# Comparison and weighting of an attention stage, issued as one operation or tile by tile

### What is the reference?

```python
qi = q[tgt]
kj = k[src] + e
vj = v[src] + e
alpha = jnp.sum(qi * kj, axis=-1) / math.sqrt(C)
amax = jax.ops.segment_max(alpha, tgt, num_segments=n)
ex = jnp.exp(alpha - amax[tgt])
den = jax.ops.segment_sum(ex, tgt, num_segments=n)
a = ex / (den[tgt] + 1e-08)
agg = jax.ops.segment_sum(a[:, :, None] * vj, tgt, num_segments=n)
```

### What does the change do?

The one comparison over 8 tiles becomes eight, one for each tile; so does the one multiplication of the features by their weights. What is computed, the order of the parts and the semaphores stay; the last of the eight raises the semaphore.

```diff
-                            dve.tensor_tensor(same[:, s], dst_row[:, s], bcast_last(dst_col[:, bass.ds(un.n * PER, PER)], P),
-                                              ALU.is_equal).then_inc(same_made, 1)
+                            for t in range(PER):
+                                mm = dve.tensor_tensor(same[:, s, t, :], dst_row[:, s, t, :],
+                                                       dst_col[:, bass.ds(un.n * PER + t, 1)].to_broadcast([P, P]), ALU.is_equal)
+                            mm.then_inc(same_made, 1)
...
-                            dve.tensor_tensor(weighted[:, un.p].rearrange("p t (h f) -> p t h f", h=2),
-                                              pr[:, un.p].rearrange("p (t h) -> p t h", h=2).unsqueeze(3).to_broadcast([P, PER, 2, GW]),
-                                              feats[:, un.s].unsqueeze(2).to_broadcast([P, PER, 2, GW]),
-                                              ALU.mult).then_inc(weighed, 1)
+                            for t in range(PER):
+                                mm = dve.tensor_tensor(weighted[:, un.p, t, :].rearrange("p (h f) -> p h f", h=2),
+                                                       bcast_last(pr[:, un.p, 2 * t:2 * t + 2], GW),
+                                                       bcast_mid(feats[:, un.s, t, :], 2), ALU.mult)
+                            mm.then_inc(weighed, 1)
```

### Where does the old version spend its time?

One profiled execution on the slowest core, in us unless ns is written; L12 is line 12 of the kernel. 1 busy time (PEld: TensorE's weight loads), 2 busy tenths in 40 slices (PEclk: granted clock), 3 DMA queues, 4 the chain that ended last, 5 costly groups with the idle time before them and its releaser, 6 DMA issues. The chain is left out here.

```text
span 5067.3 us, 79635 instructions
## 1 busy us (share of the span) xinstructions
PE 3191.9 (63%) x16421; PEld 2473.3 (49%) x16421; DVE 3213.3 (63%) x8034; ACT 1625.9 (32%) x4109; POOL 3586.0 (71%) x3443
## 2 busy tenths in 40 slices
PE   3355555555355555557588888888846666666666
PEld 2255555455233333334478787878734333333333
DVE  8666666666355555558455555555556777777775
ACT  7311111111244444444122222222223343344432
POOL 6677777777677777765677777777543777777773
PEclk9999999999855555555677777777755888888985
DMA  2133333333476766651566666666532555555552
GB/s 54 46 76 76 76 76 74 75 76 76 133 211 207 210 208 209 206 182 38 204 235 231 230 231 235 227 235 226 182 72 65 167 173 170 166 179 173 175 169 74
DMA packets 666451, 775.94 MB, mean 153 GB/s; under 512 B 259392, under 2 KB 529587, under 8 KB 666388
## 3 DMA queue, kind: packets, MB, share of 16 engines
q1 hardware_dynamic: 404340, 454.83, 29.2%
q0 software_dynamic: 111360, 133.32, 11.0%
q10 hardware_dynamic: 150688, 187.09, 10.2%
HBM read 428.34 MB, written 346.54 MB: 153 GB/s over the span
## 5 line engine op out<-in xcount | busy, mean ns | idle before, releaser
L1839 POOL DMA_INDIRECT e_feats<-n_tab,e_idx x808 | 879.9, 1089 | 315.0 <-issue 239.9
L2051 POOL DMA_INDIRECT e_bg<-b_tab,e_idx x808 | 832.9, 1031 | 257.8 <-issue 228.9
L652 POOL DMA_INDIRECT rec_s<-r_rec,r_place_i x808 | 821.7, 1017 | 247.7 <-issue 223.6
L1583 POOL DMA_INDIRECT e_x<-in_x,e_idx x707 | 728.4, 1030 | 237.6 <-issue 213.0
L614 PE MATMUL r_got<-r_seen,r_hot_t 128*128 128x25 f32 x1616 | 379.7, 388 | 448.7 <-issue 308.3
L614 PEld LDWEIGHTS r_got<-r_seen,r_hot_t 128*128 128x128 f32 x1616 | 359.9, 328 | 464.9 <-issue 309.6
L1903 PE MATMUL e_qp<-e_qg,e_same 128*128 128x194 f32 x1616 | 500.5, 496 | 41.5 <-DVE e_same L1970 41.0
L1903 PEld LDWEIGHTS e_qp<-e_qg,e_same 128*128 128x128 f32 x1616 | 469.6, 311 | 42.2 <-issue 42.2
L556 DVE SCALAR_TENSOR_TENSOR r_junk<-r_row,key,consts 128x128 bf16<-128x128 int32 x808 | 238.4, 351 | 341.0 <-DMA r_row<-in_src_flat 341.0
L2134 DVE SCALAR_TENSOR_TENSOR e_bg<-e_wd,weight_s,e_bg 128x128 f32<-128x128 f32 x808 | 230.7, 347 | 262.6 <-DMA e_bg<-b_tab,e_idx 262.5
L2091 PE MATMUL e_z<-e_h,e_w 128*128 128x512 f32 x404 | 282.2, 787 | 167.8 <-ACT e_h L2111 167.8
(11 more groups left out here) (370 smaller groups left out, 7195.5 us busy)
## 6 DMA issues: line engine op xcount, KB each, us to landing
run<-e_rows ACTq DMA_DIRECT2D x404, 256.0 KB
run<-e_rows ACTq DMA_DIRECT2D x101, 784.0 KB
q_rows<-e_zero SPq DMA_DIRECT2D x101, 776.0 KB
e_qg<-q_rows SPq DMA_DIRECT2D x101, 776.0 KB, 4.4
r_row<-in_src_flat SPq DMA_DIRECT2D x202, 256.0 KB
a_rows<-e_zero SPq DMA_DIRECT2D x101, 512.0 KB
e_ag<-a_rows SPq DMA_DIRECT2D x202, 256.0 KB, 3.8
e_dst<-dst_keys SPq DMA_DIRECT2D x101, 256.0 KB
```

The costliest lines, as they stand in the source:

```text
L652: pool.indirect_dma_start(rec_s, bass.IndirectOffsetOnAxis(place_i[:, ch.s, t:t + 1], 0), rec[:, ch.s, t, :], None).then_inc(sent[ch.s], 16)
L1583: pool.indirect_dma_start(sent_x[:, un.s, q, h, :], None, a["x"], bass.IndirectOffsetOnAxis(idx[:, un.s, h, q:q + 1], 0)).then_inc(got[un. ...
L1839: pool.indirect_dma_start(feats[:, un.s, t, 0:D], None, n_tab, bass.IndirectOffsetOnAxis(idx[:, un.at(four), t:t + 1], 0)).then_inc(got[un ...
L2051: pool.indirect_dma_start(b_g[:, ch.s, t, :], None, b_tab, bass.IndirectOffsetOnAxis(idx[:, ch.s, t:t + 1], 0)).then_inc(got[ch.s], 16)
```

### What were the times without the change?

| what | value |
|---|---|
| median of 3 runs | 5067.63 us (5051.32 to 5072.19) |
| the profiled execution: time, span | 5069.14 us, 5067.3 us |
| busy over the whole span | PE 3191.9, DVE 3213.3, ACT 1625.9, POOL 3586.0 us |
| 3000 to 3300 us, in the attention stage: PE, DVE, POOL busy | 258.58, 173.12, 217.06 us |
| the same stretch: mean TensorE clock granted | 0.78 of full speed |
| comparison, one operation (L1970) | 1192 ns |
| weighting, one operation (L2010) | 1769 ns |

### What did the forecast say?

TensorE was taken to bound the attention stage, 101 units near 12 us each. The longer comparison adds 71 us and TensorE's clock gives back 10 us, the weighting's growth being hidden: 5128 us, range 5085 to 5180.

### Faster or slower?

Run time went up by 2.0%.

| | before | after |
|---|---|---|
| median of 4 runs each | 5063.65 us (5051.32 to 5072.19) | 5164.23 us (5158.65 to 5176.83) |
| ratio, 95% interval | 1 | 1.0198 (1.0180 to 1.0216) |
| span of the profiled execution | 5067.3 us | 5166.6 us |
| attention stage, first to last spread of the maxima | 1203.3 us | 1299.1 us |
| TensorE's wait for the product with the run ends, 101 units | 100.3 us | 150.3 us |

The four rows above the last are read from the two traces: the waits by tile, and the starts of the groups of matmuls in the timeline. The 98 units leave out the first, which has no adding up behind it, and the last two, which have no fill. Of the 99.3 us by which the span grew, 95.8 us lie in the attention stage.

A forecast was written before the change was run, and what follows sets the result against it.

The forecast's parts named there:

- the comparison's growth is on the path in every unit: Attention stage: TensorE waits for the product queued behind VectorE's comparison, so its pause gains whatever the comparison gains, all 101 units.
- the comparison grows by 0.7 us, 71 us in all: VectorE's comparison, split in eight: seven more fixed costs, taken as 0.7 us in each of 101 units, 71 us.
- The lower bound given: Split comparison on VectorE: with only the fixed part of the long operations, the rise is 0.5 us.
- The upper estimate: Split comparison on VectorE: by four register-offset operations taking 1.16 us, the eight would take 2.2 us, 1.0 us more.
- the weighting's growth is hidden: VectorE's weighting grows 0.5 to 0.7 us, but ends at 3122.6 us while TensorE is still filling until 3123.6 us.
- a longer pause gives 10 us back through the clock: TensorE's clock: a longer pause may keep the engine at the faster level more often; 10 us taken off.
- the way to no slowdown that the prediction feared most: Every second unit's slow fill runs fast: 0.9 us, plus 0.4 us on spreading matmuls, 50 times, 65 us; near 5073 us.

### Why was the prediction right in its direction and range, and where it missed?

**The main cause.** The change costs 101 us (5063.65 to 5164.23 us, ratio 1.0198), all of it by the split comparison. That operation stands between TensorE's turning of the maxima and the product that lets TensorE go on. Its 0.48 us more lengthen TensorE's pause one for one, 50 us over 101 units, and with the longer pause TensorE's clock, which falls to half in the short units too, stays down twice as long in more units: the stretch from the spread to the adding up takes 6.2 us in one kind of unit and about 7.8 us in the other, and the share of the long kind rose from 52 to 80 of 98, 48 us in sum. With the comparison alone split the kernel took 5171.53 us against 5074.61 us; with nothing split and a harmless operation on VectorE that delays the product equally it took 5172.57 us.

**That the comparison's growth is on the path in every unit: right.** TensorE's wait for the product went from 100.3 to 150.3 us.

**That the comparison grows by 0.7 us, 71 us in all: too much.** It grew by 0.48 us, 50 us in all. The eight operations start 0.20 us apart ((1.67 - 0.27) / 7, with 0.27 us for one), where 0.24 us was estimated from two short operations of another stage whose start distance was 0.21 us at 100 elements. The lower bound given, only the fixed part of the long operations, was the right one: the register offset of each operation cost nothing that shows. The upper estimate, 2.2 us for eight, should have read 2.3 us by its own row, twice 1.16 us; nothing hung on it. The Trainium skill's page "VectorE: DVE Perf Modes", in the section on the TRN2 errata, says that each operation pays a fixed cost that shows between instructions, and gives 58 cycles plus the elements; at 0.96 GHz that would be an estimated 194 ns at 128 elements. The trace agrees, with 200 ns from start to start. The same section says that this sum is too small for the duration of a single operation, and here one is recorded with 273 ns.

**That the weighting's growth is hidden: right.** With the weighting alone split the ratio was 1.0004 (0.9992 to 1.0015). The slack was there because the fill ran slowly. Once six added matmuls filled the pause of the changed kernel and the clock stayed full, TensorE waited 1.26 us in the unit read, and 130.7 us over the stage, for that same weighting.

**That a longer pause gives 10 us back through the clock: wrong in sign.** This was the failed step. The prediction rightly put the fill's two durations, 5.46 and 4.55 us, down to the clock, but took the shorter for the faster level: both fills ran mostly at the lower level, with a mean granted clock of 0.52 and 0.63, and at 1.00 the fill took 2.88 us. And it guessed that a longer rest keeps TensorE at the faster level. The runs show the opposite: the pause at 0.99, 1.47 to 1.50 and 1.96 us on average gave 52, 79 or 80, and 98 long units of 98, and six matmuls put into the pause of the changed kernel gave a granted clock of 1.00 and 5027.07 us, faster than the kernel before. The size was too small as well: the way to no slowdown that the prediction feared most put 1.3 us between a slow and a fast unit, where the trace before has 7.82 against 6.17 us, 1.65 us. The two misses, 21 us too much for the comparison and 58 us on the clock, partly cancelled, so 5128 us was forecast, 36 us under the measured median, inside the range. That it came so near is in part luck.

The Trainium skill's page "TensorE: Matmul & The Clock Gate", in the section "A second HAM failure mode: psum-queue depth-cycling", tells of a kernel whose TensorE idled briefly between groups of matmuls often enough for the clock to swing between its two levels. The trace agrees in kind, with levels of 1.00 and 0.50 in each unit read, of 11 to 13 us. In this kernel 0.48 us more in one pause moved the share of slow units from a half to four fifths.

**What stays open.** What exactly the clock reacts to. With the pause filled, TensorE still stood still for 0.59 us and for 1.26 us in each unit and kept the full clock, so it is not any idle time; and whether the added matmuls held the clock by ending the rest or by adding work is not shown. Whatever lengthened the pause lengthened the unit too, and no run parted the two. The filled pause lies in the stretch between adding up and fill in which TensorE does only the short turns and the narrow spread. And four added matmuls in the kernel before held the clock in most units, not in all. None of this was taken further.

### What carries over to other kernels?

When a pause on TensorE grows, price it twice: once as the delay itself, and once as what the clock does to the matmuls behind it; compare the durations of the same matmuls in neighbouring units, and the granted clock of each, before assuming either sign. An operation split into n equal ones costs (n - 1) start overheads, here 0.06 to 0.07 us each, and whether that matters is decided by its place in the engine's order, not by its size: the same 0.48 us cost 100 us in one place and nothing in the other. Slack behind a slow stretch is borrowed; when the stretch gets faster, it is gone.

### What did the runs show of the hardware?

- The fall of the clock need not lie in the pause. Behind pauses of 1.48 us it came 0.35 to 1.15 us after TensorE had started again, in four units, and lasted about 6.8 us in the one followed closest; with a pause of 2.00 us it came about 0.3 us before the start, and the spread ran at the lower level throughout (3.54 us against 1.92 us).
- Matmuls that compute nothing made the kernel faster: with four of them in a pause of 1.00 us, the unsplit kernel went from 5068.44 to 4980.83 us, ratio 0.9836 (0.9807 to 0.9866).
- Between two comparisons of 128 elements VectorE needed no more than about 0.06 us beyond the elements themselves (0.20 us start to start, less 128 x 1.09 ns, the price of an element by the two long operations), register offset included, while one alone is recorded with 0.27 us. Records of neighbouring operations overlap, so counts times mean durations overstate a chain: 8 x 0.274 = 2.19 us against the 1.67 us that the eight took.
